# Two affine steps moved to VectorE and dummy matmuls thinned in the chain of a vision transformer

## What was changed

The scale and bias of `x2` for tile 0 and of `xm` for tile 1 go from ScalarE to VectorE; the other two stay on ScalarE. The semaphores `x2_sb` and `xm_sb` become one for each tile. On TensorE the turning of `x2` for tile 1 goes from ahead of step (0, 4) to behind its first group of matmuls. The dummy matmuls of the chain go from 23 to 13, with none left ahead of (1, 6), (1, 9) and (1, 10).

```diff
-FILL = {(0, 3): 2, (1, 3): 2, (0, 6): 4, (1, 6): 2, (0, 9): 8, (1, 9): 2, (0, 10): 1, (1, 10): 2}
+FILL = {(0, 3): 1, (1, 3): 1, (0, 6): 3, (0, 9): 7, (0, 10): 1}
...
 # TensorE
-                if k == 3:
-                    pe.wait_ge(xn2_done, t + 1)
-                    features(t, C[0]).then_inc(x2_ps, 1)
+                if k == 3 and t == 0:
+                    pe.wait_ge(xn2_done, 1)
+                    features(0, C[0]).then_inc(x2_ps, 1)
                 if k == 4:
-                    pe.wait_ge(x2_sb, 2 * (t + 1))
+                    pe.wait_ge(x2_sb[t], 2)
...
                         last.then_inc(qk2_ps, 1)
+                        if t == g == 0:
+                            pe.wait_ge(xn2_done, 2)
+                            features(1, chain_bank[1][0]).then_inc(x2_ps, 1)
...
                 if k == 10:
-                    pe.wait_ge(xm_sb, KC * (t + 1))
+                    pe.wait_ge(xm_sb[t], KC)
...
 # ScalarE
-                if k == 3:
+                if k == 3 and t == 1:
                     act.wait_ge(x2_ps, t + 1)
...
-                if k == 9:
+                if k == 9 and t == 0:
                     act.wait_ge(xm_ps, t + 1)
...
 # VectorE
+                if k == 2 and t == 1:
+                    dve.wait_ge(attn2_in, ATTN2_IN)
+                    dve.wait_ge(x2_ps, 1)
+                    for i in range(2):
+                        VE.tensor_scalar(x2[i][0:KB, 0 * OR:1 * OR], chain_bank[0][0][0:KB, i * OR:(i + 1) * OR],
+                                         aff[:, 2 * i:2 * i + 1], aff[:, 2 * i + 1:2 * i + 2], ALU.mult, ALU.add).then_inc(x2_sb[0], 1)
                 if k == 2:
                     normalize(t, xn2[:, t, :], h2[:, t, :], rs2, rstd2_done[t], 1, xn2_done)
...
                     dve.wait_ge(moe_in, MOE_IN)
+                    if t == 0:
+                        dve.wait_ge(xm_ps, OT)
+                        for c in range(KC):
+                            VE.tensor_scalar(xm[:, c, token_cols(1)].rearrange("p (s n) -> p s n", n=TOK),
+                                             tokens(chain_bank[1][1][:, c * OR:(c + 1) * OR]), aff2[:, 2 * c:2 * c + 1],
+                                             aff2[:, 2 * c + 1:2 * c + 2], ALU.mult, ALU.add).then_inc(xm_sb[1], 1)
                     dve.wait_ge(router_ps, t + 1)
```

More of the change, by code:

```diff
@@ L323, in build @@
         hown_b, h2_done, u_done, ub_done, xn2_done = sem("hown_b"), sem("h2_done"), sem("u_done"), sem("ub_done"), sem("xn2_done")
-        x2_ps, x2_sb, qk2_ps, qk2_sb = sem("x2_ps"), sem("x2_sb"), sem("qk2_ps"), sem("qk2_sb")
+        x2_ps, x2_sb, qk2_ps, qk2_sb = sem("x2_ps"), sems("x2_sb", OT), sem("qk2_ps"), sem("qk2_sb")
         v2_ps, v2_sb = sems("v2_ps", OT), sem("v2_sb")
@@ L328, in build @@
                                                           sem("ot_sb"), sem("mix_ps"))
-        xp_done, xm_n, xm_ps, xm_sb, router_ps, gap_done, ratio_done = (sem("xp_done"), sem("xm_n"), sem("xm_ps"), sem("xm_sb"),
+        xp_done, xm_n, xm_ps, xm_sb, router_ps, gap_done, ratio_done = (sem("xp_done"), sem("xm_n"), sem("xm_ps"), sems("xm_sb", OT),
                                                                       sem("router_ps"), sem("gap_done"), sem("ratio_done"))
@@ L955, in chain @@
                     copy(nt[:, t, :, :], C[0][0:KB, 0:NG * OR].rearrange("p (g n) -> p g n", g=NG)).then_inc(nt_sb, 1)
-                if k == 3:
+                if k == 3 and t == 1:
                     act.wait_ge(x2_ps, t + 1)
[L958 to L961, removed]
+                    act.wait_ge(attn2_in, ATTN2_IN)
+                    affine_out(x2[0][0:KB, tok], C[0][0:KB, 0:OR], 0, x2_sb[t])
+                    affine_out(x2[1][:, tok], C[0][0:KB, OR:2 * OR], 2, x2_sb[t])
                 if k == 5:
@@ L975, in chain @@
                          pair_bank[t][:, :, 0:HG * S].rearrange("p s (g n) -> p s g n", g=HG)).then_inc(ot_sb, 1)
-                if k == 9:
+                if k == 9 and t == 0:
                     act.wait_ge(xm_ps, t + 1)
-                    if t == 0:
-                        act.wait_ge(moe_in, MOE_IN)
+                    act.wait_ge(moe_in, MOE_IN)
                     for c in range(KC):
@@ L982, in chain @@
                                              tokens(C[1][:, c * OR:(c + 1) * OR]), ACT.Identity,
-                                             bias=aff2[:, 2 * c + 1:2 * c + 2], scale=aff2[:, 2 * c:2 * c + 1]).then_inc(xm_sb, 1)
+                                             bias=aff2[:, 2 * c + 1:2 * c + 2], scale=aff2[:, 2 * c:2 * c + 1]).then_inc(xm_sb[0], 1)
                 if k == 12:
```

## What the kernel has to compute

```python
h = tok_embed(x)                                   # 32 images, 36 patches + class token, D = 192
h = h + nystrom_attention(layernorm(h))            # 64 landmarks, pseudo-inverse in 6 iterations
y = layernorm(h)                                   # what follows is the block's own ("ffn") part:
x2 = _ln(y, ln1_g, ln1_b)                          # (x - m) / sqrt(v + EPS) * g + b
y = y + out_proj(attention(x2 @ in_proj_w.T + in_proj_b))
xm = _ln(y, ln2_g, ln2_b)
logits = xm @ router_w.T + router_b                # 8 experts, the best 2 weighted
out = y + sum_e combine[:, e] * (gelu(xm @ w1[e] + b1[e]) @ w2[e] + b2[e])
result = h + out
```

## Where the time went without the edit

| what | value |
|---|---|
| time, median of 3 runs | 174.18 us (173.28 to 175.37) |
| the profiled execution's own time | 172.82 us |
| its span (slowest core; all cores 170.2 to 171.0) | 171.0 us |
| PE busy | 162.3 us (95%) |
| PE weight loads busy | 144.9 us (85%) |
| DVE busy | 93.8 us (55%) |
| ACT busy | 69.8 us (41%) |
| POOL busy | 51.2 us (30%) |
| dummy matmuls L506, whole kernel | 68 passes, 11.6 us |
| granted TensorE clock, by core | 0.994 to 1.000 of full speed |

### One profiled run, no edit

One profiled execution on the slowest core, in us unless ns is written; L12 is line 12 of the kernel. 1 busy time (PEld: TensorE's weight loads), 2 busy tenths in 40 slices (PEclk: granted clock), 3 DMA queues, 4 the chain that ended last, 5 costly groups with the idle time before them and its releaser, 6 DMA issues.

```text
span 171.0 us, 6327 instructions; the slowest of 8 cores (170.2 to 171.0 us)
## 1 busy us (share of the span) xinstructions
PE 162.3 (95%) x2708; PEld 144.9 (85%) x2708; DVE 93.8 (55%) x323; ACT 69.8 (41%) x192; POOL 51.2 (30%) x104
## 2 busy tenths in 40 slices
PE   7996999999999999999999998999989999999982
PEld 5786989977988788779999987978879999999982
DVE  1026355892992986977566637783576344433311
ACT  3001458437256485452433342046446144443320
POOL 8254333152341331435566626400520000000000
PEclk9999999999999999999999999999999999999999
DMA  6899863599950000000000009995000000000000
GB/s 104 240 276 314 288 150 97 140 288 306 315 236 0 4 0 0 4 4 6 0 0 0 0 9 287 308 313 198 0 0 6 0 4 2 4 0 4 0 4 27
DMA packets 7232, 16.83 MB, mean 98 GB/s; under 512 B 1362, under 2 KB 3243, under 8 KB 7212
## 3 DMA queue, kind: packets, MB, share of 16 engines
q1 hardware_dynamic: 7094, 16.49, 32.3%
q10 hardware_dynamic: 118, 0.06, 0.1%
HBM read 16.43 MB, written 0.11 MB: 97 GB/s over the span
## 4 chain that ended last, share of the span: by engine, by line
PE 70%; DVE 13%; DMA 4%; POOL 4%; issue 3%; ACT 3%; SPq 1%; DVEq 0%; ACTq 0%; POOLq 0%
PE ps L677 14%; PE ps L844 11%; PE ps L828 10%; PE ps L535 7%; PE ps L584 6%; PE ps L565 5%; PE ps L566 4%; DMA own_pos_sb<-pos_own 4%; PE ps L596 3%; PE ps L502 2%; DVE ex_sb L1054 1%; PE ps L695 1%; PE ps L749 1%; ACT qm_sb L872 1%; DVE mx_sb L1052 1%
## 5 line engine op out<-in xcount | busy, mean ns | idle before, releaser
L996 ACT ACTIVATE ht_sb<-ps,b1t_sb 128x148 f32<-128x148 f32 x48 | 15.8, 381 | 22.8 <-PE ps L828 19.8
L1253 DVE TENSOR_TENSOR ht_sb<-ht_sb,cb_sb 128x148 f32<-128x148 f32 x48 | 13.3, 310 | 19.8 <-ACT ht_sb L996 19.5
L828 PE MATMUL ps<-xm_sb,w1t_sb 64*128 64x148 f32 x288 | 21.1, 293 | 0.1
L828 PEld LDWEIGHTS ps<-xm_sb,w1t_sb 64*128 64x128 f32 x288 | 18.9, 187 | 1.6 <-issue 1.2
L844 PE MATMUL ps<-ht_sb,w2t_sb 128*64 128x148 f32 x288 | 19.9, 291 | 0.0
L844 PEld LDWEIGHTS ps<-ht_sb,w2t_sb 128*64 128x64 f32 x288 | 17.9, 137 | 0.9 <-issue 0.9
L1284 POOL TENSOR_TENSOR ex_sb<-ex_sb,rz_sb 114x304 f32<-114x304 f32 (+1 forms) x18 | 11.6, 645 | 22.0 <-DVE rz_sb L1065 22.0
L1325 POOL TENSOR_TENSOR v_sb<-x_sb,cst_sb 128x228 f32<-128x228 f32 x24 | 14.4, 634 | 11.0 <-PE ps L677 11.0
L535 PE MATMUL ps<-first_in_sb,pt_oth_sb 128*126 128x192 f32 x96 | 17.2, 328 | 0.0
L535 PEld LDWEIGHTS ps<-first_in_sb,pt_oth_sb 128*126 128x126 f32 x96 | 15.5, 188 | 1.0 <-issue 0.9
L584 PEld LDWEIGHTS ps<-kt_sb,qm_sb 128*114 128x114 f32 x128 | 14.0, 180 | 1.5 <-issue 1.0
(11 more groups left out here) (173 smaller groups left out, 261.0 us busy)
## 6 DMA issues: line engine op xcount, KB each, us to landing
w1t_sb<-w SPq DMA_DIRECT2D x8, 576.0 KB, 11.2
w2t_sb<-w SPq DMA_DIRECT2D x8, 576.0 KB, 6.9
pt_oth_sb<-pat_oth SPq DMA_DIRECT2D x8, 378.0 KB, 8.9
wqk_sb<-wqk SPq DMA_DIRECT2D x3, 192.0 KB, 7.7
pickt_sb<-pick SPq DMA_DIRECT2D x1, 512.0 KB
first_in_sb<-first SPq DMA_DIRECT2D x1, 402.0 KB, 5.8
wv_sb<-wv SPq DMA_DIRECT2D x4, 72.0 KB
wproj_sb<-wproj SPq DMA_DIRECT2D x1, 288.0 KB
```

Of the source, the lines that this page charges most:

```text
L828: last = mm(h_bank[hidden_bank(j + i)][:, 0:MC], w1t[rows, e, f // 2, c, :], xm[rows, c, :], start=(c == 0), stop=(c == KC - 1))
L996: nc.scalar.activation(ht[:, j % RING, :], h_bank[hidden_bank(j)][:, 0:MC], ACT.Gelu, bias=b1t[:, e, f:f + 1])\
L1253: VE.tensor_tensor(ht[:, j % RING, :], ht[:, j % RING, :], cb[:, j // FC, :], ALU.mult).then_inc(hc_done, 1)
```

## Expected

The chain's end was taken to pass between engines: TensorE at step 4, VectorE behind the first router. Only step 4 gained, 174.18 - 0.1 = 174.1 us; predicted 174.0 us, range 173.1 to 174.9 us.

## Measured

New time over old: 1.0344, so slower.

The kernel became slower: 180.24 us (180.01 to 180.58, 3 runs) against 174.18 us, a ratio of 1.0344 with a 95% interval of 1.0241 to 1.0448. The span of the slowest core went from 171.0 to 177.3 us.

A forecast was written before the change was run, and what follows sets the result against it.

The forecast's parts named there:

- The clock as the way to the slower side: Around the routers, TensorE's clock at half for some 4 us: about 178 us; slower by over 1%, chance 0.05.
- The dummies end before or with the data, so removing them gives nothing.: Ahead of steps 6 and 9: the dummies end before or with the data, so removing them gains nothing.
- VectorE's `x2`: Step 4's query and key matmuls: two VectorE operations end near 105.8, TensorE starts near 105.85; gain about 0.1 us.
- The routers: Between the routers: without two dummies TensorE enters the experts about 0.6 us earlier, which becomes waiting for VectorE.
- The sum: Whole kernel: 0.1 us gained and nothing else, 174.18 - 0.1 = 174.1 us.

## Looking back

### Why the prediction was wrong

The main cause is TensorE's clock. With the change, TensorE idles for 1.10 instead of 0.36 us around the turning to features for the second attention (step 3), and on five of eight cores the granted clock then fell to half for 10.2 to 17.1 us, in the middle of the query, key, score and value matmuls, which TensorE does without waiting for anyone. Both parts of the change open that idle time: thinning the dummies in the kernel before, with nothing else changed, took it to 0.88 us, and moving the affine steps with all dummies kept took it to 0.65 us. The slowest core took 177.3 us, a core that kept its clock 171.5 us. With the change whole but for its dummy matmuls, enough of them at step 3 to fill those two waits and the later ones back, no core fell and the kernel took 174.31 us, 1.0039 times before (0.9999 to 1.0078), where the change took 1.0344 times before.

The counts go with the idle time at step 3. Falls and their places are read from the profiled execution of each kernel. The column after them is of all executions: it counts the cores whose mean clock was under 0.972, which in these profiles are the cores that spent 10 us or more in all at half clock before the last few us of the span.

| kernel | TensorE idle at step 3, us | cores fallen at 107 to 110 us | first fallen at 117 to 124 us | cores under 0.972, all executions | median time, us (ratio to the runs of before beside it) |
|---|---|---|---|---|---|
| before | 0.36 | 0 of 8 | 0 | 0 of 208 | 174.18 |
| change, waits at step 3 filled, later dummies back | none listed | 0 | 0 | 0 of 80 | 174.31 (1.0039) |
| before, only later dummies out | 0.36 | 0 | 3 | 3 of 72, without the execution of 197.3 us | 174.89 (1.004) |
| change, all dummies back | 0.65 | 1 | 0 | 7 of 32 | 178.26 (1.032) |
| change, only step 3's dummies back | 0.65 | 2 | 3 | 8 of 32 | 179.86 (no ratio) |
| before, the same ten dummies out | 0.88 | 4 | 2 | 25 of 48 | 179.12 (1.0224) |
| change, only later dummies back | 1.10 | 6 | 0 | 25 of 32 | 179.48 (1.0318) |
| the change | 1.10 | 5 | 1 | 19 of 24 | 180.24 (1.0344) |

Point by point:

- *The clock as the way to the slower side.* The prediction named the mechanism, priced it at about 178 us and gave slower by over 1% a chance of 0.05. The failed step is the reading behind that chance: the clock had stayed at full speed in the chain and through a wait of 1.3 us in another stage, and this was taken as room to spare. It was no margin for the chain with other waits in it. The place was also wrong: I put the danger at the routers, and it was at step 3. The fall came 1.3 to 3.0 us after the second of the two waits had ended, so it struck the matmuls of steps 4 and 5, where TensorE sets the end. Nor was it rare, as a chance of 0.05 says: all three executions of the change took 180.01 us or more. The later dummies, taken out alone, let three cores fall at 122 to 124 us, but the time rose only to 174.89 us, 1.004 times before (1.0004 to 1.0077).
- *"The dummies end before or with the data, so removing them gives nothing."* True of the order of work: taken out of the kernel before with nothing else changed, the ten left a core that kept its clock as it was (scores 4.77 us and VectorE's router work 18.13 us after the first turning, 4.77 and 18.12 us before). But they had kept TensorE occupied: its idle time at step 3 went from 0.36 to 0.88 us, four of eight cores fell, and the kernel took 1.0224 times before (1.0141 to 1.0308). The prediction put this term at nothing.
- *VectorE's `x2`: ready 0.75 us after the first turning's start, a gain of 0.1 us.* This term was mis-sized and has the wrong sign. I took 0.23 us for one such operation from a copy of 72x74 and let two overlap; they took 0.35 us and came 0.27 us apart, so that TensorE could start 1.12 us after the turning, and with the second turning now inside the matmuls the scores start 0.25 us later than before. "VectorE: DVE Perf Modes" of the Trainium skill, in its section on the TRN2 errata, gives 120 cycles and one for each element at 0.96 GHz for a read from PSUM; the estimate from that page is 0.20 us for 76 elements, and the trace's 0.35 us decides. TensorE's wait for this `x2` is new, and the dummies as they were leave it open: with all of them back TensorE still idled 0.65 us and one core fell, and with that wait filled too none did.
- *The routers: TensorE enters the experts 0.6 us earlier and then waits.* It entered them only 0.04 us earlier (18.84 us after the first turning, 18.88 us before). The three operations for `xm` took 0.88 us, and the second router waited 0.28 us for them. Worse, they stand ahead of VectorE's own router work, which starts at 18.41 instead of 18.12 us; 0.25 us of that comes from step 3. That VectorE's top two are the path there was right: the shares' turn came 0.28 us later, as VectorE did.
- *The sum.* At full clock the change is worth +0.3 us and not -0.1 us, which by itself would have stayed within 1%. The other 5.8 us, between core 4 and the slowest core, go with the clock.

"TensorE: Matmul & The Clock Gate" of the Trainium skill (Part 1) describes two states of TensorE's clock, between which a gate goes by how busy TensorE has been recently, watched on a free-running count that does not start with the kernel. The trace agrees with the two states (only 0.50 and 1.00 stand between the transitions in the chain) and fits the rest: the same waits at the same place made core 6 fall at 107.6 us, core 1 at 109.6 us and cores 3 and 4 not at all.

What stays open: dummies put back both shorten the idle time and add matmul work, and no run here separates the two. The change with the waits of step 3 filled and the later dummies left out was not tried, so how many of the dummies are needed is not shown. In the profiled executions of the changed kernel and most of the others one to three cores also fell for some 3 to 7 us near 75 us, in the pseudo-inverse that no edit touches; this too was left.

### What to carry to other kernels

A dummy matmul in front of a wait is not free to take out because the order of work does not need it: judge it by the idle time that is left around it, and look at the granted clock of every core and not of one. When the slowest of eight cores is timed, one core in eight that loses its clock already costs most of what five do: the change took 180.24 us, and 178.26 us with all its dummies put back, where one core of the profiled execution fell. Here 0.65 us of idle time instead of 0.36 us was enough for that. If another engine's step in a TensorE chain gets slower, the fillers ahead of the new wait have to grow with it, and those that stand inside a wait cost nothing here: two more left the next matmul at 1.12 us after the first turning.

### What the runs showed that I had not expected

- TensorE fell to half clock after 0.58 + 0.52 us of idle time within 2 us and then stayed there for 10.2 to 17.1 us although it was busy all the time (8.00 of 8.00 us from 110 to 118 us on cores 6 and 7).
- Under identical waits the cores of one run differ by up to 5.8 us, which goes with whether their clock falls and for how long.
- An affine step of 96x76 from PSUM on VectorE took 0.35 us, against 0.41 us on ScalarE: moving it saved 0.06 us for one operation, while the old place had been hidden behind the second turning.
- The same half clock cost little where TensorE waits for VectorE anyway: a core that fell at 122 us for 6.8 us ended at 172.0 us, where the cores that kept their clock ended at 170.1 to 171.1 us.
